# Half of the means' matmuls moved to GpSimd adds in four normalisations, and the experts' rows fetched by the load queue one block earlier

### What is the reference?

```python
def _layernorm(x, axis=-1, eps=1e-05):
    m = jnp.mean(x, axis=axis, keepdims=True)
    v = jnp.var(x, axis=axis, keepdims=True)
    return (x - m) / jnp.sqrt(v + eps)
...
    x = x + _L0_ffn_ref(_layernorm(x, axis=-1), ...)      # attention, then the experts
    x = x + _L1_attn_ref(_layernorm(x, axis=-1), ...)
    x = x + _L1_xattn_ref(_layernorm(x, axis=-1), ...)
    x = x + _L1_ffn_ref(_layernorm(x, axis=-1), ...)
    return x
```

### What does the change do?

In the four normalisations that centre and whose input lies ready (the double norm before the causal attention, the norm before the experts, those before the second cross attention and the feed-forward), GpSimd adds the two channel halves of chunks 1 to 3, and TensorE does one matmul on the sum in place of two. The fetch of `ys` goes from GpSimd, at the start of the next block, to the load queue (SP) at the end of the experts' block, into the free tile `H2` in place of `lo`. The seven idle matmuls are gone; five stand at the end of TensorE's part of the experts' block.

```diff
+    joins = NCH - 1 if centre and not arrives else 0
...
             def means(c):
+                if c and joins:
+                    pe.wait_ge(halves_joined.sem, halves_joined.at(c))
+                    pe.matmul(ps[:, c, :], k.inv[:, :], sq[:, c, 0, :], start=True, stop=True).then_inc(mean_ready.sem, 1)
+                    return
                 for b in range(C):
...
         def _(pool):
-            if arrives:
-                arrives.fetch(pool)
+            for c in range(1, joins + 1):
+                pool.tensor_tensor(sq[:, c, 0, :], src[:, 0, c * W:(c + 1) * W], src[:, 1, c * W:(c + 1) * W],
+                                   ALU.add).then_inc(halves_joined.sem, 1)
... the same in norm_twice
-    def fetch(self, pool):
+    def fetch(self, sp):
         per = W // P
         for c in range(NCH):
-            pool.dma_start(self.rows[:, c * per:(c + 1) * per, :],
-                           self.k.ys[c * W:(c + 1) * W, :].rearrange("(t p) d -> p t d", p=P))\
-                .then_inc(self.here[c].sem, 16)
+            sp.dma_start(self.rows[:, c * per:(c + 1) * per, :],
+                         self.k.ys[c * W:(c + 1) * W, :].rearrange("(t p) d -> p t d", p=P))\
+              .then_inc(self.here[c].sem, 16)
 
     def turn(self, pe, c):
-        if c == 0:
-            keep_busy(self.k, pe, 2 * NCH - 1, 7)
         pe.wait_ge(self.here[c].sem, self.here[c].at(16))
...
             all_tiles(sp, body)
+            sp.wait_ge(late_in.sem, late_in.at(16 * len(late)))
             for p in range(2):
                 sp.wait_ge(y_stored[p].sem, y_stored[p].at(16 * ((NT + 1 - p) // 2)))
-            sp.wait_ge(late_in.sem, late_in.at(16 * len(late)))
+            gathered.fetch(sp)
...
             down_half(Beat(None, NT - 1), 1, e[NT - rest])
+            keep_busy(k, pe, XT, 5)
...
-             arrives=Gathered(k, o[:, :, :].rearrange("p c n -> p (c n)").rearrange("p (t d) -> p t d", d=D)))
+             arrives=gathered)
```

More of the change, by code:

```diff
@@ L111, in norm @@
     summed, taken, done, count = k.sig("summed"), signals_taken(k), *takes_of(tiles)
-    went_by, out_stored = k.sig("went_by"), k.sig("out_stored")
+    went_by, out_stored, halves_joined = k.sig("went_by"), k.sig("out_stored"), k.sig("halves_joined")
     affine = weight is not None
+    joins = NCH - 1 if centre and not arrives else 0
     with ExitStack() as ctx:
@@ L367, in norm @@
     filled.passed(len(fills))
+    halves_joined.passed(joins)
     if arrives:
@@ L388, in norm_twice @@
     scaled, scaled_dve, normed = k.sig("scaled"), k.sig("scaled_dve"), k.sig("normed")
-    moved, factor_ready = k.sig("moved"), k.sig("factor_ready")
+    moved, factor_ready, halves_joined = k.sig("moved"), k.sig("factor_ready"), k.sig("halves_joined")
     BY_POOL, VAR = NCH // 2, NCH
@@ L411, in means @@
             def means(c):
+                if c:
+                    pe.wait_ge(halves_joined.sem, halves_joined.at(c))
+                    pe.matmul(ps[:, c, :], k.inv[:, :], sq[:, c, 0, :], start=True, stop=True).then_inc(mean_ready.sem, 1)
+                    return
                 for b in range(C):
@@ L500, in _ @@
         def _(pool):
+            for c in range(1, NCH):
+                pool.tensor_tensor(sq[:, c, 0, :], src[:, 0, c * W:(c + 1) * W], src[:, 1, c * W:(c + 1) * W],
+                                   ALU.add).then_inc(halves_joined.sem, 1)
             pool.wait_ge(moved.sem, moved.at(16 * len(loads)))
@@ L511, in norm_twice @@
     root_ready.passed(2 * NCH + 1)
+    halves_joined.passed(NCH - 1)
     newton.passed(2 * NCH)
@@ L567, in __init__ @@
         self.turned, self.added = k.sig("projected"), k.sig("added")
-    def fetch(self, pool):
-        pass
     def turn(self, pe, c):
@@ L2128, in decoder @@
         w, wo = w.rearrange("p (c n) -> p c n", c=C), wo.rearrange("p (c n) -> p c n", c=C)
+        gathered = Gathered(k, H2[:, :, :].rearrange("p c n -> p (c n)").rearrange("p (t d) -> p t d", d=D))
         experts(k, a, H2, vec, room[0].rearrange("p (c n) -> p c n", c=C), room[1].rearrange("p (t d) -> p t d", d=D + 1),
                 [(w, a["lin_qkv"]), (w1, a["ff_w1"]), (w2, a["ff_w2"]), (wo, a["lin_proj"]),
-                 (bias, a["lin_bias"]), (same, a["same_head"])])
+                 (bias, a["lin_bias"]), (same, a["same_head"])], gathered)
         t1, t2 = (k.sb(n, [P, size], PART, ctx=ctx)[:, :] for n, size in (("ff_t1", C * FF), ("ff_t2", FF // P * D)))
-        linear(k, w, wo, bias, same, w1, w2, t1, t2, H2[:, :, :].rearrange("p c n -> p (c n)")[:, 0:C * FF])
+        linear(k, w, wo, bias, same, w1, w2, t1, t2, H2[:, :, :].rearrange("p c n -> p (c n)")[:, 0:C * FF], gathered)
         cross_one(k, a)
@@ L2207, in causal_batch, with experts @@
                      beside=taps(HN, hcs, vec, b + 1) if b + 1 < B else (), by_pe=0 if b + 1 < B else 1)
-def experts(k, a, H2, vec, HN, rows, late):
+def experts(k, a, H2, vec, HN, rows, late, gathered):
     nc, ps, X = k.nc, k.ps, k.X
@@ L2238, in experts @@
         with ExitStack() as c2:
-            run_tiles(k, wv, wp, rows, slot, slot_f, counts[:, TT + NT:], expert, weights_in, NT, late, c2)
+            run_tiles(k, wv, wp, rows, slot, slot_f, counts[:, TT + NT:], expert, weights_in, NT, late, gathered, c2)
         weights_in.passed(32)
@@ L2383, in next, with run_tiles @@
         return Beat(self.i, self.c + n)
-def run_tiles(k, wv, wp, rows, slot, slot_f, places, expert, weights_in, NT, late, ctx):
+def run_tiles(k, wv, wp, rows, slot, slot_f, places, expert, weights_in, NT, late, gathered, ctx):
     nc, ps = k.nc, k.ps
@@ L2620, in run_tiles, with linear @@
         s.passed(2 * NT)
-def linear(k, w, wo, bias, same, w1, w2, t1, t2, space):
+def linear(k, w, wo, bias, same, w1, w2, t1, t2, space, gathered):
     nc, ps, X = k.nc, k.ps, k.X
```

### What does the profiler show before the change?

The page is one execution under the profiler, slowest core; times in us unless marked ns, Lnnn a source line. Parts: engine busy times, 40 slices in busy tenths (PEclk is TensorE's granted clock), DMA queues, the critical chain, the costliest instruction groups (busy, mean ns, idle before and its releaser), DMA issues. The chain is left out here.

```text
span 2663.7 us, 38653 instructions
## 1 busy us (share of the span) xinstructions
PE 2261.7 (85%) x12380; PEld 1168.0 (44%) x12381; DVE 1966.2 (74%) x1854; ACT 1824.1 (68%) x2848; POOL 1316.4 (49%) x517
## 2 busy tenths in 40 slices
PE   7788888888888888888888896879968979998988
PEld 2344444444434444444444342422422356665547
DVE  6899999999978999999999367772493222225655
ACT  5999999999959999999999344117405631112256
POOL 2199998999933999989999111000000040110010
PEclk8999999999999999999999978979989989999999
DMA  2510001000015000010000021001001160011000
GB/s 99 139 38 28 24 28 44 27 25 28 24 74 135 27 28 28 28 40 28 28 28 16 19 76 55 1 1 49 17 1 34 33 250 22 22 68 38 0 11 32
DMA packets 58297, 112.66 MB, mean 42 GB/s; under 512 B 13251, under 2 KB 19267, under 8 KB 57168
## 3 DMA queue, kind: packets, MB, share of 16 engines
q1 hardware_dynamic: 49408, 98.24, 12.0%
q0 software_dynamic: 8784, 13.03, 1.6%
HBM read 84.97 MB, written 25.97 MB: 42 GB/s over the span
## 5 line engine op out<-in xcount | busy, mean ns | idle before, releaser
L1493 POOL TENSOR_TENSOR hs<-hs,c_bc 128x2048 f32<-128x2048 f32 x256 | 1166.4, 4556 | 61.2 <-DVE hs L1544 45.7
L1544 DVE TENSOR_TENSOR_SCAN hs<-decays,ps 128x512 f32<-128x512 f32 x512 | 610.7, 1215 | 27.4 <-ACT decays L1507 8.8
L1544 DVE TENSOR_TENSOR_SCAN hs<-decays,carry,ps 128x512 f32<-128x512 f32 x512 | 621.6, 1269 | 5.6 <-PE ps L1571 4.6
L1579 PE MATMUL ps<-hs,sel 128*64 128x512 f32 x2048 | 496.4, 605 | 16.5 <-POOL hs L1493 16.2
L1571 PE MATMUL ps<-ident,dbu_even 128*128 128x128 f32 x2048 | 296.6, 284 | 96.3 <-DVE hs L1544 64.0
L1571 PE MATMUL ps<-ident,dbu_odd 128*128 128x128 f32 x2048 | 294.8, 283 | 92.2 <-DVE hs L1544 61.5
L1507 ACT ACTIVATE decays<-delta_far,A 128x512 f32<-128x512 f32 x512 | 355.5, 706 | 7.3 <-DVE hs L1544 7.1
L1507 ACT ACTIVATE decays<-delta_near,A 128x512 f32<-128x512 f32 x512 | 355.8, 706 | 1.5 <-DVE hs L1544 1.5
L1515 ACT ACTIVATE dbu_odd<-du_turned,b_turned 128x512 f32<-128x512 f32 x512 | 355.5, 706 | 0.0
L1515 ACT ACTIVATE dbu_even<-du_turned,b_turned 128x512 f32<-128x512 f32 x496 | 344.4, 706 | 0.0
L1571 PEld LDWEIGHTS ps<-ident,dbu_even 128*128 128x128 f32 x2048 | 221.0, 142 | 246.3 <-DVE hs L1544 193.9
(11 more groups left out here) (325 smaller groups left out, 2616.2 us busy)
## 6 DMA issues: line engine op xcount, KB each, us to landing
c_bc<-c_rows SPq DMA_DIRECT2D x256, 128.0 KB, 2.8
o_rows<-osb SPq DMA_DIRECT2D x26, 256.0 KB
u_rows<-u SPq DMA_DIRECT2D x4, 1024.0 KB, 4.5
d_rows<-delta SPq DMA_DIRECT2D x4, 1024.0 KB, 4.2
delta_near<-d_rows SPq DMA_DIRECT2D x4, 1024.0 KB, 10.0
hs<-u_rows SPq DMA_DIRECT2D x4, 1024.0 KB, 6.7
delta_far<-d_rows SPq DMA_DIRECT2D x4, 1024.0 KB, 13.3
w_down<-in_expert_proj SPq DMA_DIRECT2D x1, 4096.0 KB, 38.9
```

Of the source, the lines that this page charges most:

```text
L1493: pool.tensor_tensor(x, x, spread(c_bc[:, g, :], 4), ALU.mult).then_inc(weighed.sem, 1)
L1544: dve.tensor_tensor_scan(hs[:, quad % RING, n, :], decays[:, s % RING, :], ps[:, DBU + s % RING, :], carry[:, at(i * GB, g), blk] if q els ...
L1579: mm = pe.matmul(ps[lo:lo + DB, ACC + quad % 2 * 2 + j // 2, :], k.sel2[:, :], hs[:, quad % RING, j, :], start=False, stop=False, skip_gro ...
```

### How long did it take before?

| what | value |
|---|---|
| median of 3 runs | 2673.68 us (2667.2 to 2674.04) |
| profiled execution: its time / its span | 2665.48 us / 2663.7 us |
| busy: TensorE matmul, VectorE, ScalarE, GpSimd | 85%, 74%, 68%, 49% of the span |
| mean granted TensorE clock | 0.965 |
| normalisation before the experts, first to last PE record | 2124.3 to 2140.0 us |
| end of the experts' block, to the first turned piece | 2413.9 to 2426.2 us |

### What did the forecast say?

The prediction took both parts to lie in short stages where one chain through all engines sets the time. Fetch 5 us plus normalisations 3.9 (3.3 + 0.6) made 8.9 us, hence 2664.8 us; range 2658 to 2671 us.

### What happened to the run time?

The edit hardly moved the run time (-0.29%).

The changed kernel takes 2663.5 us (median of 19 runs, 2655.04 to 2668.47), the kernel before 2671.8 us in the same comparison (19 runs, 2663.48 to 2681.05). The ratio is 0.9971, with a 95% interval of 0.9960 to 0.9981: between 5 and 11 us less. The profiled execution of the changed kernel spans 2657.9 us, that of before 2663.7. Single runs of one kernel lie up to 18 us apart, so the two spans are of little use as a whole: the untouched work ahead of the cross attention's normalisation alone takes 1485.3 us in the one and 1480.2 in the other. The stages that the change touches are compared one by one, each from its own first instruction; the normalisations' lengths repeat within 0.05 us from run to run.

A forecast was written before the change was run, and what follows sets the result against it.

The forecast's parts named there:

- The fetch brings 5 us: Experts' rows coming back: load queue issues at about 2416.5, TensorE waits for the first piece alone, until about 2421; 5 us.
- The filler now runs while the stores land: End of the experts' block: the idle matmuls run during the last stores; no size of its own given.
- its slow side: TensorE idles before the first piece, its clock falls, GpSimd's adds come late: about 2679 us; slower by over 0.3%: 0.07.
- A normalisation gains about 1.1 us: Normalisations: one matmul replaces two, then ScalarE's roots and squares set the pace; about 1.1 us each, 3.3 together.
- The double norm gains 0.6 us: Double norm before the causal attention: VectorE has more to do there, so 0.6 us is counted.
- GpSimd's adds are done before TensorE asks: Normalisations: adds of about 1.2 us each start with the block, so chunk 1 is ready before TensorE asks.

### Why was the prediction right, and where its terms were off?

The kernel got 8.3 us faster (2671.8 to 2663.5 us, ratio 0.9971, interval 0.9960 to 0.9981), where 8.9 us were forecast. The main cause is the experts' rows coming back earlier: from the experts' last down projection to the means of the next normalisation's last chunk it took 28.48 us before and takes 22.59 us after, 5.9 us less. The halved means of the four normalisations bring the other 4.2 us. Each part done alone shortened its own stages and not the other's: with the adds alone the normalisations took what they take in the changed kernel and the stretch from the last down projection 28.99 us, with the fetch alone that stretch took 24.09 us and the normalisations what they took before. The whole times of the two (ratios 0.9983, 0.9968 to 0.9997, and 0.9989, 0.9974 to 1.0003) are too uncertain to be added up.

*The fetch brings 5 us, because idle matmuls and not the transfer set the start.* The mechanism held, the size is 5.9. From the last store to the first turn 12.33 us became 6.38, where about 7.15 were forecast: 2.14 us because the load queue issues as soon as the store has landed and not behind the end of the block (2.45 us after the store's start, the prediction had said about 2.65), 3.15 us because the seven matmuls no longer stand behind the arrival (with only these taken out of the old kernel the first piece was there 4.59 us after its issue), and 0.66 us because a piece fetched by the load queue is there after 3.93 us. What the forecast did not see is why the seven matmuls stood so late. They took 8.32 us because TensorE, idle for 5.34 us before them, ran the first half at 1.2 GHz; at the pace of the changed kernel's ten records (4.45 us) fourteen would take about 6.2 us, an estimate, so about 2.1 of the 3.15 us were the clock's.

*The filler now runs while the stores land*, said as if that were free of effect. It is not: this step was left without a term. TensorE's clock depends on it. Without the five matmuls behind the last down projection TensorE idled 7.57 us, turned two pieces in 3.67 us at 1.2 GHz, and the stage took 24.21 us in place of 22.59. With the seven matmuls of the old kernel merely removed, only 1.7 of the 3.15 us remained, for the same reason: TensorE had idled 10.34 us. And 3.3 us of idleness are left ahead of the first piece: in one profile of three with that gap (the one with the fetch changed alone) the clock fell and the stage took 24.09 us; with the gap filled by two more idle matmuls it took 22.47. So the fetch is worth 4.4 to 5.9 us by the clock, and the clock's fall, which the prediction kept for its slow side, cost 1.5 us and not the whole gain. The Trainium skill, "TensorE: Matmul & The Clock Gate", Part 1, says that idleness throttles the array and recent activity releases it; these rows agree, with 1.97 us against 1.09 for the same eight turns.

*A normalisation gains about 1.1 us, not the 2.6 us that TensorE saves, because ScalarE sets the pace.* Measured 1.29, 1.23 and 1.27. (The means of a chunk take 1.02 us in place of 1.88, three times: 2.6 us. Half of the 1.88 us, as the forecast put it, would have made 2.8.) What chunk 1 saves is lost at once: TensorE waits 1.54 us for the first squares in place of 0.69. But from its first root on, ScalarE's squares and roots run without a gap up to the last variances, where ScalarE had idled 0.96 and 0.48 us. The last variances start 1.45 us earlier, and 0.16 us of it goes where VectorE's inverse root stands beside GpSimd's scaling: 1.30 us in place of 1.15.

*The double norm gains 0.6 us.* It gained 0.40: its third chunk is centred 0.85 us earlier, but behind that VectorE is the busy engine, with one idle stretch of 0.38 us up to its last scaling.

*GpSimd's adds are done before TensorE asks.* So it was: 1.24 us each (1.2 forecast), and the means of chunk 1 started without a wait.

The terms measure 10.1 us in the profiles, where 8.9 were forecast. Of these, 1.4 us are lost again in both profiles of the changed kernel, by a fall of the clock in the linear attention (5.23 us in place of 3.86 for the same work), which the forecast had no term for; 8.7 are left. Where the clock falls at the first piece instead, the terms sum to 8.6. The 8.3 us of the timing, with an interval of 5 to 11, agree with each of these; that they lie so near the forecast 8.9 is in part luck, as terms that were too small and a loss that was not foreseen cancel.

### What carries over to other kernels?

Look for what ends the wait: where filler work ends just before the consumer starts and the transfer has long landed, the filler is the path; move it ahead of the wait rather than dropping it, where it runs at full clock (ten records in 4.45 us here, against fourteen in 8.32 behind the wait) and leaves less idleness while the data travel. A read-back of rows that the last store has completed belongs on a queue that is waiting for that store already, inside the same block (the queue and the block were changed together, so the runs do not tell their shares apart). And relieving one engine of a pipeline is worth only the next engine's idle time (here ScalarE's 1.44 us per normalisation, of which 1.2 to 1.3 came through, out of 2.6 saved on TensorE).

### What did the runs show of the hardware?

The granted clock fell after 3.30 us of idleness in one profile and stayed at full speed after 3.25 us in two others, in the same code of the stage in which the experts' rows come back. What the engine had done before was the same, ten records of idle matmuls; why it differed is open. In the linear attention, the same code in all eight profiles, it fell behind a wait of 1.89 us in three (both of the changed kernel, and that of the old kernel without its idle matmuls) and stayed in five. So the length of the last idle stretch does not tell by itself whether the clock falls.

VectorE's operations beside a running GpSimd operation were slowed by kind: the centring, which reads one operand from PSUM, was no slower beside GpSimd's adds (2.35 us for two) than without them (1.22 us for one), while the inverse root on two SBUF operands took 1.30 us beside GpSimd's scaling and 0.69 alone. It waited rather than ran slower: it ended 0.55 us behind the scaling that had started before it, whenever it had started itself (started 2138.61, ended 2139.72 behind a scaling that ended 2139.17; started 2141.40, ended 2142.70 behind 2142.15; in the kernel before 1.15 us long and again 0.55 us behind). The Trainium skill, "SBUF — State Buffer", section "SBUF: two separate sides", says that a VectorE operation with two SBUF inputs and a GpSimd operation that reads SBUF share one port pair, which the first to start holds; these numbers agree.
